# An LSTM cell's tanh kept in the forget gate's PSUM bank

### Which function is being tuned?

```
def step(carry, x_t):
    h, c = carry
    g = x_t @ Wih.T + h @ Whh.T + bias
    i, f, gg, o = jnp.split(g, 4, axis=-1)
    c = sigmoid(f) * c + sigmoid(i) * tanh(gg)
    h = sigmoid(o) * tanh(c)
    return ((h, c), None)
for p in range(1, 5):                       # window lengths
    wins = h[:, :nw * p, :].reshape(Bv * nw, p, Hd)
    last = _lstm_last(Wih[p-1], Whh[p-1], bih[p-1], bhh[p-1], wins)
    h = h.at[:, idx, :].set(last...)        # into the window's last position
```

### What does the change do?

The tanh of the cell is written into the job's forget bank instead of the cell gate's place in SBUF, and the product with the output gate reads it there. The cell gate of the job two later now waits only for the cell (`c_ready`) before it overwrites its place in SBUF, and the forget products of that job wait for the new state (`hid_ready`) instead of the cell.

```diff
 def tanh_cell(job):
     act.wait_ge(c_ready, job.number + 1)
-    nc.scalar.activation(gates[:, q, G_:G_ + 1, 0:n], c[:, ds(g, 1), 0:n], ACT.Tanh).then_inc(tanh_ready, 1)
+    nc.scalar.activation(forget_bank(job), c[:, ds(g, 1), 0:n], ACT.Tanh).then_inc(tanh_ready, 1)
 ...
 def lstm_gates(job, buffers_used, prev=None):
-    at_least(act, {I_: c_ready, G_: hid_ready, O_: hid_lo_ready}[gt], buffers_used)
+    at_least(act, {I_: c_ready, G_: c_ready, O_: hid_lo_ready}[gt], buffers_used)
 ...
 def hidden(job):
-    nc.vector.tensor_tensor(gates[:, q, O_, 0:n], gates[:, q, O_, 0:n], gates[:, q, G_, 0:n],
+    nc.vector.tensor_tensor(gates[:, q, O_, 0:n], gates[:, q, O_, 0:n], forget_bank(job)[:, 0, :],
                             ALU.mult).then_inc(hid_ready, 1)
 ...
 def lstm_products(job, buffers_used):
     if gt == F_:
-        pe.wait_ge(c_ready, buffers_used)
+        pe.wait_ge(hid_ready, buffers_used)
```

### What does the profiler show before the change?

The page is one execution under the profiler, slowest core; times in us unless marked ns, Lnnn a source line. Parts: engine busy times, 40 slices in busy tenths (PEclk is TensorE's granted clock), DMA queues, the critical chain, the costliest instruction groups (busy, mean ns, idle before and its releaser), DMA issues.

```text
span 445.7 us, 8770 instructions
## 1 busy us (share of the span) xinstructions
PE 402.0 (90%) x2317; PEld 327.5 (73%) x2317; DVE 330.2 (74%) x866; ACT 317.7 (71%) x626; POOL 239.7 (54%) x250
## 2 busy tenths in 40 slices
PE   2799999998999999999999999997699987869964
PEld 1578888876688888999999899996677644423343
DVE  3788999786667576766566676668889999857766
ACT  3557777776977776876687787774388877869544
POOL 2446666678565555555455565557887887200000
PEclk9999999999999999999999999999899999989988
DMA  7710000000000000000000000000000000000018
GB/s 266 312 25 1 0 0 0 1 1 0 1 0 0 1 1 0 0 1 0 1 1 0 1 2 0 1 1 0 2 0 1 1 1 0 0 0 1 0 52 325
DMA packets 3625, 11.20 MB, mean 25 GB/s; under 512 B 784, under 2 KB 1168, under 8 KB 3216
## 3 DMA queue, kind: packets, MB, share of 16 engines
q1 hardware_dynamic: 3600, 10.90, 6.5%
HBM read 6.71 MB, written 4.19 MB: 24 GB/s over the span
## 4 chain that ended last, share of the span: by engine, by line
PE 53%; DVE 20%; issue 14%; ACT 5%; POOL 5%; DVEq 1%; DMA 1%; POOLq 0%; ACTq 0%
PE ps L947 14%; PE ps L949 13%; PE ps L948 13%; PE ps L941 8%; PE ps L968 3%; DVE st L652 2%; DVE X L869 2%; DVE gates L805 2%; DVE half L658 2%; DVE st L888 2%; POOL gates L473 2%; PE ps L1061 1%; ACT f_in L524 1%; ACT gates L529 1%; POOL rstd L412 1%
## 5 line engine op out<-in xcount | busy, mean ns | idle before, releaser
L529 ACT ACTIVATE gates<-ps,lstm_bias 128x512 f32<-128x512 f32 (+2 forms) x264 | 139.4, 567 | 42.3 <-PE ps L949 38.3
L805 DVE TENSOR_TENSOR gates<-gates 128x336 f32<-128x336 f32 (+2 forms) x72 | 50.9, 707 | 57.0 <-ACT gates L547 57.0
L947 PE MATMUL ps<-h_hi,w_hi 128*128 (+3 forms) x264 | 86.2, 327 | 1.9 <-ACT gates L529 1.9
L948 PE MATMUL ps<-h_lo,w_hi 128*128 (+3 forms) x264 | 83.7, 317 | 0.0
L949 PE MATMUL ps<-h_hi,w_lo 128*128 (+3 forms) x264 | 83.7, 317 | 0.0
L947 PE MATMUL ps<-rec_hi,w_hi 128*128 (+3 forms) x240 | 80.2, 334 | 3.2 <-DVE rec_lo L751 3.2
L949 PE MATMUL ps<-rec_hi,w_lo 128*128 (+3 forms) x240 | 79.0, 329 | 0.0
L948 PE MATMUL ps<-rec_lo,w_hi 128*128 (+3 forms) x240 | 78.8, 328 | 0.0
L466 POOL TENSOR_TENSOR rec_lo<-gates,rec_hi 128x256 f32 (+5 forms) x48 | 44.5, 927 | 40.1 <-DVE rec_hi L809 40.1
L947 PEld LDWEIGHTS ps<-h_hi,w_hi 128*128 128x128 f32 x264 | 50.3, 190 | 7.5 <-issue 2.4
L473 POOL TENSOR_TENSOR gates<-gates 128x256 f32<-128x256 f32 (+2 forms) x48 | 46.2, 963 | 12.2 <-ACT gates L529 11.5
(11 more groups left out here) (102 smaller groups left out, 759.6 us busy)
## 6 DMA issues: line engine op xcount, KB each, us to landing
out<-X SPq DMA_DIRECT2D x6, 512.0 KB, 2.7
X<-x SPq DMA_DIRECT2D x2, 1024.0 KB, 13.9
c<-lstm_w SPq DMA_DIRECT2D x1, 1792.0 KB, 10.1
X<-x SPq DMA_DIRECT2D x3, 512.0 KB, 8.6
out<-X SPq DMA_DIRECT2D x4, 256.0 KB, 2.1
X<-x SPq DMA_DIRECT2D x2, 256.0 KB, 2.8
graph_sb<-graph SPq DMA_DIRECT2D x1, 256.0 KB, 4.2
lin_sb<-lin_w SPq DMA_DIRECT2D x2, 128.0 KB, 2.2
```

The costliest lines, as they stand in the source:

```text
L529: nc.scalar.activation(dst, ps[:, k_bank, 0:n], func, bias=bias).then_inc(done, 1)
L805: nc.vector.tensor_tensor(gates[:, q, O_, 0:n], gates[:, q, O_, 0:n], gates[:, q, G_, 0:n], ALU.mult).then_inc(hid_ready, 1)
L947: nc.tensor.matmul(out_at, w_hi[:, m, w], hi, start=start, stop=False)
L948: nc.tensor.matmul(out_at, w_hi[:, m, w], lo, start=False, stop=False)
```

### How fast was the old version?

| what | value |
|---|---|
| median of 3 runs | 447.71 us (447.37 to 448.1) |
| the profiled execution's own time, and its span | 447.52 us, 445.7 us |
| busy PE, DVE, ACT, POOL | 402.0, 330.2, 317.7, 239.7 us |
| PE busy of 150 to 180, 180 to 210, 210 to 240 us | 30.00, 29.99, 30.00 us |
| PE busy of 240 to 270, 270 to 300 us | 29.22, 30.00 us |
| PE, DVE, POOL busy of 300 to 320 us | 13.13, 15.67, 15.72 us |
| PE, DVE, POOL busy of 345 to 375 us | 25.94, 28.51, 23.97 us |
| DVE idle before L805, ended by ACT's tanh (L547) | 57.0 us over 72 products |

### What was predicted before the run?

TensorE was taken to set the pace through the recurrent part, VectorE and GpSimd from 300 us. 447.7 plus 1.5 lost minus 0.9 given back made about 448.3 us, range 446.3 to 450.2.

### Faster or slower?

New time over old: 0.9967, so close to no change.

The changed kernel takes 446.93 us (median of 20 runs, 445.93 to 448.52) against 448.17 us for the kernel before (20 runs, 447.37 to 449.74). The ratio is 0.9967, with a 95% interval of 0.9956 to 0.9977: about 1.5 us faster by the ratio (1.24 by the two medians). The two profiled executions do not show this in their spans (446.0 us after, 445.7 before), because stages that the change does not touch differ between any two executions; so the traces are compared stage by stage.

What follows compares the result with a forecast made beforehand.

Steps and rivals of the forecast that it cites:

- nearly all inside TensorE's shadow: Recurrent part: the product's shortening, about 10 us of VectorE over 72 products, was claimed hidden behind busy TensorE.
- a loss of 1.5 us: Recurrent part: forget products waiting for the new state stall TensorE, 0.6 to 1 us near 185, 0.5 to 1 at 232-262.
- a return of 0.9: Entry to the closing loop: the product beside GpSimd's gather shortens from 1.97 to 0.43 us, counted as 0.5 to 1 us.
- the other side: Strongest faster case: closing-loop entry keeps all 1.5 us, next copy precedes next gather, stalls under 0.5 us: 446.4 us.
- the entry of the closing loop: One product beside GpSimd's gather, on the chain of waits, gets shorter; the copy behind meets the gather; 0.5 to 1 us gained.
- The price of the hold: Recurrent part: forget products wait for the new state of the job two back, not its cell; about 1.5 us lost.
- a pair like that at 241.40: Three-gate job between: forget products began at 241.40, new state ended only at 242.00; stall of some 0.65 us claimed.

### Why was the prediction wrong?

The main cause of the measured outcome: the product that makes the new state reads only one operand from SBUF, so VectorE and GpSimd stop holding each other up. VectorE then falls less behind TensorE in the stretches where jobs with and without a forget gate alternate, and stalls of TensorE that were there before go away. With the forget bank held and the tanh in PSUM, but the product reading SBUF again (and the cell gate waiting for the state again, which that needs), the kernel took 451.54 us against 448.6 for the kernel before, and the recurrent part 195.86 us against 193.18 with the change. With that same wait, the tanh written to SBUF and the product reading PSUM, the recurrent part took 193.43 us. It is the contention that counts, and not a faster read: before, the nine products of 336 columns with no GpSimd operation beside them took 0.51 us each, and the fifteen beside one 0.80 on average and up to 1.54; after, all take 0.50 to 0.51.

**The step that failed: "nearly all inside TensorE's shadow".** The forecast gave the shorter product in the recurrent part no gain at all, since TensorE's busy time was full from 150 to 240 us and from 270 to 300, and so had a loss of 1.5 us and a return of 0.9. In the recurrent part the kernel before lost about 2.0 us in stalls ahead of input-gate products: 0.3 at 194.71, inside a stretch shown as full, and 1.7 between 244 and 259 us, in the one stretch whose busy time fell short (29.22 of 30.00 us from 240 to 270) and in which the forecast saw no gain. A busy column hides most of such stalls: matmul durations of 0.29 us overlap at a spacing of 0.12, and a gap of 0.3 between two starts still counts as busy. Only the longest, 0.74 us of idle time at 254.52, appeared as such. In the forecast it stood for nothing; it was the sign of a lag that grows with each pair of jobs. The size of the term was low as well: the forecast put the shortening at about 10 us over 72 products, and they fell from 50.9 to 36.5 us, by 14.4.

The forecast was 448.3 us, 0.6 more than the 447.71 known then; the change gained 1.5. That the measured 446.93 us lies inside the forecast range of 446.3 to 450.2 is luck, as is its nearness to the 446.4 us named for the other side: that way needed the full 1.5 us at the entry of the closing loop and stalls under 0.5 us, and the runs show 1.14 us of stalls and no such gain.

How the lag grows is in VectorE's rows. TensorE needs 4.78 us for a pair of one 336-column job with four gates and one 256-column job with three (forget products at 236.62 and 241.40 before). VectorE's products of such jobs came 5.09 us apart before (246.58 and 251.67), and 4.88 after (246.08 and 250.96). Part of the 0.21 us can be read off: the product of the three-gate job, GpSimd's input product beside it, and the copy and the forget product behind it. In the timelines of VectorE and GpSimd, kernel before:

```profile
248.57 0.49 DVE L805 TENSOR_TENSOR gates<-gates 128x256 f32<-128x256 f32 x1 [0.64 <-ACT gates L547]
249.21 0.77 DVE L809 CAST rec_hi<-gates 128x256 f32 x1
249.90 0.50 DVE L826 TENSOR_TENSOR ps<-ps,c 128x336 f32<-128x336 f32 x1
...
248.74 1.08 POOL L473 TENSOR_TENSOR gates<-gates 128x336 f32<-128x336 f32 x1
```

and after:

```profile
248.05 0.42 DVE L805 TENSOR_TENSOR gates<-gates,ps 128x256 f32<-128x256 f32 x1 [0.62 <-ACT ps L547]
248.62 0.68 DVE L809 CAST rec_hi<-gates 128x256 f32 x1
249.22 0.50 DVE L826 TENSOR_TENSOR ps<-ps,c 128x336 f32<-128x336 f32 x1
...
248.24 0.91 POOL L473 TENSOR_TENSOR gates<-gates 128x336 f32<-128x336 f32 x1
```

From the start of the product to the start of the forget product, 1.33 us became 1.17. The product here was hardly longer before (0.49 against 0.42). But GpSimd's operation, begun 0.17 us into it, took 1.08 instead of 0.91 us, and the copy that follows ended 0.15 us after that operation in either kernel; a copy of this size with nothing beside it takes 0.29. So a product that is not slow itself can still delay the next step through GpSimd. The forecast counted the product's own duration alone.

The Trainium skill, "SBUF — State Buffer", section "Who interferes with whom", says that a VectorE instruction with two SBUF inputs contends with a GpSimd instruction that reads SBUF, one with at most one SBUF input does not, outside the modes that take both ports, which a copy can enter, and that the order of issue decides who blocks. The traces agree: at 336 columns the product takes 690 ns with two SBUF operands and 504 with one, and GpSimd's input product beside it 1049 and 909.

**The price of the hold was real, but smaller, and wrong in its terms.** The forecast expected some 0.65 us of stall for a pair like that at 241.40 (by its rows 0.60), and 1.5 us in all. The changed kernel has 1.14 us of forget-gate stalls, and moving the tanh to the output bank, which removes them, shortened the recurrent part by 0.80 us. At 241.40 itself nothing is lost any more: the forecast set the new wait against the old lag, though the shorter product shrinks that lag. Where the product stays on SBUF, the wait costs 0.31 us in each such pair, and the recurrent part lengthens by 1.51 us. That this equals the forecast 1.5 is luck: it is what is left of 3.64 us of forget-gate stalls when the 2.0 us of old input-gate stalls, which the forecast did not have, go away.

**The entry of the closing loop.** The forecast was right that the long product of 1.97 us falls to about 0.43 (0.42) and that the copy behind it meets the same gather (0.70 became 1.43 us). Of the 0.9 us credited, the whole closing loop kept 0.25, and it was as short (87.08 us) in the kernel whose product reads SBUF again and took 2.00 us at that place. No gain of the product is shown there. Since the clock in that loop differed between the executions, its part stays open within some tenths.

**The tanh's target.** ScalarE's tanh of 336 columns takes 454 ns into PSUM and 483 into SBUF. The Trainium skill, "ScalarE: Activation LUTs", section "Step-by-step: what each stage is for", says that writing to PSUM is the faster of the two; the trace agrees. With the tanh put back into SBUF, and the cell gate's wait with it, the kernel took 447.48 us and kept its gain, so this is at most a small part of it.

### What carries over to other kernels?

Where one engine seems always busy, count the gaps between the starts of its instructions against their usual spacing before calling another engine's work hidden: overlapping durations cover stalls of a few tenths of a microsecond, and these show whether an engine off the path is falling behind. When a buffer is held longer, compare its new release with the next user's start in the changed schedule, and choose the buffer whose next writer comes last: the output bank instead of the forget bank brought the ratio from 0.9967 to 0.9934. Two engines that get in each other's way cost twice, so look at the partner's durations as well as at your own.

### What was not expected of the hardware?

One execution of the same kernel differs from another by up to 2.6 us (445.93 to 448.52 for the changed kernel), and there it goes with TensorE's mean granted clock: at 0.975 the six runs took 447.77 to 448.52 us, at 0.982 and above the seven took 445.93 to 446.48. It is no rule for every kernel: of the 27 runs of the kernel before that were taken with the experiments, those at 0.978 alone spread from 447.08 to 449.58 us. The windows of 20 to 30 us show a difference of clock in the two profiled executions, first before, then after. TensorE had been busy 7.30 and 7.70 of the 10 us ahead.

```profile
20.00:30.00 10.00, 8.56 (x53) 7.10 (x54) 8.76 (x38) 4.92 (x9) 6.23 (x8) 1.00 0.13 36
```

```profile
20.00:30.00 10.00, 9.05 (x52) 8.20 (x53) 8.58 (x37) 5.05 (x9) 5.79 (x7) 0.83 0.14 41
```

The third figure from the end (1.00 and 0.83) is the granted clock, a mean over stretches at 2.4 and at 1.2 GHz. What TensorE did just before, again first before, then after:

```profile
20.55 1.16 PE L941 MATMUL ps<-graph_sb,u 128*128 128x128 f32 x8 [1.95 <-DVE u L764]
```

```profile
20.95 2.07 PE L941 MATMUL ps<-graph_sb,u 128*128 128x128 f32 x8 [2.31 <-DVE u L764]
```

It had waited 1.95 and 2.31 us for VectorE. In the other three traces the same wait is 2.60 us where this window also shows 0.83 (the product on SBUF again), and 1.69 us in both that show 1.00. So the longer wait and the lower clock go together here; whether one brings the other was not tried. Some 0.4 us of the changed kernel's lag is there when these products start, and 0.8 us when the window's first 512-column product does (25.25 before, 26.03 after), in a part that the change does not touch. This hides more than half of its gain in the profiled pair.

The last row of the table by stages, 0.86 us, is less clear. It is longer than before in all four kernels traced later, by 0.68 to 1.28 us, and none has a changed instruction there. From 395 to 400 us the mean granted clock is 0.66 both before and after, but the lower clock begins about 0.2 us after the first product of the second linear layer before and about 1.6 us after it in the changed kernel, and 0.7 of the 0.86 us arise by the ninth product of that layer, 10 us into the row. That the place of the lower clock is the cause was not tried.
